# A four-sequence transformer sandwich on one core: the last feed-forward network's pieces moved two half steps later, and the expert tiles' bias halves prepared four half steps earlier

## The chip, the core and the metric

The kernel runs on one core of a Trainium2 chip. The core has five engines that each run their own list of instructions in order and meet through semaphores: TensorE (PE: matrix products and transposes, results in PSUM), VectorE (DVE), ScalarE (ACT), GpSimd (POOL), and SyncE (SP), which here only starts DMAs. The metric is the device time of one execution in microseconds (us); lower is better. Before the change three runs gave 828.93, 829.1 and 826.94 us, median 828.93.

## The reference

The input is four sequences of 512 tokens with 128 features, all float32. Four stages follow each other, each of the form x = x + norm(stage(norm(x))):

```python
x = x + norm(attention_0(norm(x)))      # causal, 16 heads, learned bias by distance
x = x + norm(ffn_0(norm(x)))            # down(silu(gate(x)) * up(x)), 384 hidden, int weights
x = x + norm(attention_1(norm(x)))      # 16 heads, projections by quaternion algebra
x = x + norm(experts(norm(x)))          # 8 experts, top 2 per token, 512 hidden, tanh-gelu
```

The last one computes for each token the softmax of 8 router scores, takes the two largest, runs those two experts (`h = gelu(x @ w1[e] + b1[e])`, `y = h @ w2[e] + b2[e]`) and sums the two `y` by their probabilities. The kernel is to return the same four sequences of 512 x 128.

## The kernel before, in words

**Stages.** Every sequence b goes through named stages, each written as one Python generator per engine. H is the head of the first attention, A that attention, F the feed-forward network and the projections of the second attention, S the spreading of its queries and keys through device memory, Q the second attention, N the norm and router behind it, X the expert products by tiles for sequences 0 to 2 (tokens sorted by expert, 15 tiles of 128 rows), C the sum of the two experts of each token, D the dense form of the experts for the last sequence.

**Order.** The function `plan` (line 64) writes the order by hand. There are six rounds of 64 half steps. In round r the first attention works on sequence r, F on r - 1, Q on r - 2. In every half step Q has one piece, and the table of `put(r, first, stage, b, n, every)` calls puts n pieces of a stage from half step `first` on. Each engine's program is what its generators yield piece by piece in this order, so each engine's order is fixed before the run. A piece of one stage that waits for a semaphore holds up every later piece of every stage on that engine.

**Round 4.** This is where the change is. No first attention is left to fill the engines. What runs is Q of sequence 2 (one chunk each half step), F of sequence 3 (the last FFN), X of sequence 0, and the ends of N 0 and start of N 1.

- Q: in each half step PE computes one chunk of scores (line 1821, keys of one of 4 head groups times queries, 128x512), into one of two banks, and ACT takes its exponential (line 975). Chunk i waits for the exponential of chunk i - 2. Every fourth half step PE multiplies four exponentiated chunks with the values (line 1836); it does so behind the chunk of half step 17, 21, 25 and so on. After a whole head group DVE copies the result (`late`, signal `outT2_ready`, line 1069), PE turns it (line 1700), and DVE divides it by the sums (lines 1242 and 1243, `attn2_ready`). PE's next values product waits for that division, as it writes the same bank.
- F: pieces 0 to 4 are the output projection and norm (DVE ends them with `xn`, line 1136). Piece 5 is the first turn: PE transposes `xn` (line 1537) and ACT copies it to `xnT`. Pieces 7 to 18 are three rounds of gate product (line 1759), tanh on ACT (line 938), a product on DVE (line 1288), up product (line 1768, in a bank of its own in the last FFN) and a second product on DVE (line 1299, signal `up_apart_used`, for which the next up product waits). Pieces 19 and 20 are the two halves of the down projection (line 1777). Pieces 20 to 24 are the second norm on DVE. Piece 25 is the second turn, again line 1537; it is put by a `put` of its own at half step 39.
- X: in piece j PE transposes the rows of tile j (line 1882), DVE copies them (`probsT`, line 1069, signal `xgT_ready`), PE multiplies the bias and up weights of tile j - 1 (lines 1894 and 1897), ACT squares and takes tanh (lines 1024 and 1008), DVE combines (lines 1453 and 1437), PE does the down product of tile j - 3 (line 1909), and DVE adds its bias (line 1445). POOL copies the weights of the tile's expert (lines 752 to 761, signal `wc_ready`) and may be four tiles ahead.
- Ahead of the first tile of sequence 0, X prepares the biases: SP loads `b1` and `b2`, POOL clears `b1_two` and builds `b1_pick`, and DVE splits `b1` into a rounded half and a rest (three instructions, lines 1421 to 1425, signal `b1_ready`). POOL's first weight copy waits for `b1_ready`.

The turns, products and copies through bank 7 of PSUM (`bank7`) take turns by the counters `b7_full` and `b7_free`, in the order of `plan`.

## Time and profile before

| | before |
|---|---|
| runs | 828.93, 829.1, 826.94 us |
| the profiled execution's own time | 829.26 us |
| its span, first to last instruction | 827.1 us |
| PE busy | 714.4 us, 86% |
| PE weight loads | 491.1 us, 59% |
| ACT busy | 487.8 us, 59% |
| DVE busy | 415.5 us, 50% |
| POOL busy | 178.9 us, 22% |
| mean granted clock of PE | 0.958 of 2.4 GHz |

How to read it: about 2.2 us of the execution's own time lie outside the span. PE is the engine that is busy most, and the chain that ended last runs over PE from 734 us on, so PE has no wait there. Before that, PE's waits are short and many. The change touches only round 4, which lies between about 496 us and 580 us of the span.

### The profile page before, as it was taken

To read this page: it belongs to the slowest core of one execution; us is meant where nothing else is said; L and a number is where in the kernel's file an instruction comes from. 1 tells how busy PE (TensorE), PEld (TensorE's weight loads), DVE (VectorE), ACT (ScalarE), POOL (GpSimd) and SP (SyncE) were. 2 spreads that over 40 slices of the span, in tenths; PEclk is the share of its full clock that TensorE was granted. 3 is DMA by queue.
4 is the path that set the end of the run, shared out by engine and by line. 5 is a ranking of instruction groups with operands and counts; after the bars stand their busy time and mean duration, and the time that the engine had idled before them with its cause. 6 is when DMAs were issued, how large, how long until landed. Compare 5 with 4: busy or idle time off the path is not lost. (4 is left out here: it accounts for less than half of the span.)

```text
span 827.1 us, 20028 instructions
## 1 busy us (share of the span) xinstructions
PE 714.4 (86%) x7633; PEld 491.1 (59%) x7633; DVE 415.5 (50%) x1391; ACT 487.8 (59%) x1075; POOL 178.9 (22%) x307
## 2 busy tenths in 40 slices
PE   5779998999889999888999986888896879689996
PEld 3557775666645656655566653465662657367875
DVE  3344626484254384225355566474775655561147
ACT  3465575476667587766858754548653556455531
POOL 7100120000100000010100005033316287044430
PEclk9998999999899999999999999989997999989998
DMA  4610310000600100421000322000331021111110
GB/s 118 213 15 5 158 8 6 5 2 15 182 6 17 17 2 1 135 67 17 3 17 2 108 73 75 20 20 23 122 97 52 23 74 47 29 36 36 36 45 26
DMA packets 72354, 40.36 MB, mean 49 GB/s; under 512 B 42726, under 2 KB 62140, under 8 KB 72132
## 3 DMA queue, kind: packets, MB, share of 16 engines
q1 hardware_dynamic: 70468, 35.81, 15.6%
q0 software_dynamic: 1536, 3.15, 1.3%
q8 instruction: 61, 1.00, 0.5%
q14 instruction: 33, 0.27, 0.1%
q10 hardware_dynamic: 256, 0.13, 0.1%
HBM read 20.98 MB, written 17.96 MB: 47 GB/s over the span
## 5 line engine op out<-in xcount | busy, mean ns | idle before, releaser
L975 ACT ACTIVATE late<-ps 128x512 f32<-128x512 f32 x256 | 150.8, 604 | 133.7 <-PE ps L1821 132.0
L1257 DVE TENSOR_REDUCE neg_max<-ps 128x2 f32<-128x32 f32 (+31 forms) x128 | 90.3, 706 | 158.3 <-PE ps L1665 153.3
L1821 PE MATMUL ps<-q_heads,k_parts 128*128 128x512 f32 x256 | 131.1, 530 | 15.5 <-ACT late L975 12.6
L815 ACT ACTIVATE probsT<-ps 128x128 f32<-128x128 f32 (+3 forms) x271 | 103.1, 429 | 68.2 <-PE ps L1680 48.3
L901 ACT ACTIVATE probs<-ps,neg_max 128x16 f32<-128x16 f32 (+31 forms) x256 | 110.3, 493 | 15.9 <-DVE neg_max L1257 15.3
L1680 PE MATMUL ps<-ident,probs 128*128 128x128 f32 x640 | 97.5, 283 | 11.0 <-ACT probs L901 10.7
L679 POOL TENSOR_TENSOR q_wide<-qT,eighth_mask 128x1024 f32<-128x1024 f32 x16 | 31.3, 1956 | 285.2 <-PE ps L1665 159.5
L1680 PEld LDWEIGHTS ps<-ident,probs 128*128 128x128 f32 x640 | 75.9, 143 | 28.3 <-ACT probs L901 15.8
L1821 PEld LDWEIGHTS ps<-q_heads,k_parts 128*128 128x128 f32 x256 | 47.9, 195 | 66.2 <-ACT late L975 42.8
L1836 PE MATMUL ps<-late,v_two 128*9 128x512 f32 x512 | 70.8, 627 | 9.6 <-DVE late L1243 7.9
L1658 PE MATMUL ps<-kT_two,q_wide 64*64 64x262 f32 (+16 forms) x1024 | 74.3, 356 | 4.2 <-DMA q_rel<-q_by_token 2.3
L1661 PE MATMUL ps<-toep,q_rel 64*64 64x262 f32 (+16 forms) x1024 | 71.4, 341 | 0.0
L752 POOL COPY probsT<-w1T 128x512 f32 x45 | 28.8, 641 | 136.1 <-DVE probsT L1445 74.9
L1909 PE MATMUL ps<-probsT 128*128 128x128 f32 x360 | 50.3, 285 | 1.1 <-DVE probsT L1445 1.1
L1897 PEld LDWEIGHTS ps<-probsT 128*128 128x128 f32 x360 | 49.2, 202 | 3.0 <-issue 1.4
L1658 PEld LDWEIGHTS ps<-kT_two,q_wide 64*64 64x64 f32 x1024 | 32.7, 140 | 30.4 <-issue 22.8
L1897 PE MATMUL ps<-probsT 128*128 128x128 f32 x360 | 50.2, 285 | 0.0
L1909 PEld LDWEIGHTS ps<-probsT 128*128 128x128 f32 x360 | 46.4, 201 | 3.3 <-issue 3.2
L725 POOL DMA_INDIRECT x_by_expert<-xn,row_no x24 | 23.4, 974 | 107.7 <-DVE row_no L1408 101.6
L1661 PEld LDWEIGHTS ps<-toep,q_rel 64*64 64x64 f32 x1024 | 41.2, 141 | 8.6 <-issue 1.0
L1693 PE MATMUL ps<-probsT,v_two 128*9 128x128 f32 x1280 | 41.1, 286 | 0.3 <-issue 0.3
L1035 ACT ACTIVATE late<-ps,b1T 128x512 f32<-128x512 f32 x32 | 22.0, 688 | 29.7 <-PE ps L1920 29.7
(274 smaller groups left out, 1144.9 us busy)
## 6 DMA issues: line engine op xcount, KB each, us to landing
k_parts<-k_half SPq DMA_DIRECT2D x16, 256.0 KB, 3.1
q_parts<-q_half SPq DMA_DIRECT2D x16, 256.0 KB, 3.8
k_parts<-k_parts SPq DMA_DIRECT2D x16, 256.0 KB, 3.0
q_heads<-q_parts SPq DMA_DIRECT2D x64, 64.0 KB, 1.9
x_by_expert<-q_heads SPq DMA_DIRECT2D x3, 960.0 KB, 5.8
probsT<-x_by_expert SPq DMA_DIRECT2D x45, 64.0 KB, 1.8
y_by_expert<-probsT SPq DMA_DIRECT2D x45, 64.0 KB, 1.5
q_rel<-q_by_token SPq DMA_DIRECT2D x128, 8.0 KB, 2.4
```

What stands on the lines that cost most here:

```text
L815: return nc.scalar.activation(o, i, ACT.Copy)
L901: nc.scalar.activation(probs[:, k, 0:L], ps[:, k, 0:L], ACT.Exp, bias=neg_max[:, n % 4, o:o + 1]).then_inc(exp_ready.sem, 1)
L975: nc.scalar.activation(head_probs[:, i % SLOTS, :], ps[:, banks[i % len(banks)], :], ACT.Exp).then_inc(e2_ready.sem, 1)
L1257: nc.vector.tensor_reduce(neg_max[:, n % 4, :], ps[:, k:k + OCT, 0:QS * (n + 1)], axis=AXX, op=ALU.max, negate=True).then_inc(max_ready.se ...
L1658: mm(bank[:, nears[z]:ends[z]], q_wide[rows, t % 2, blocks[z], :, :], kT[rows, nears[z]:ends[z]], start=(not nears[z]), stop=False, skip_g ...
L1661: mm(bank[:, nears[z]:ends[z]], q_rel[rows, t % 2, blocks[z], :, :], toep[rows, S - ends[z] + nears[z]:S], start=False, stop=False, skip_g ...
L1680: last = nc.tensor.transpose(ps[:, turned_bank(b, n, o), c * P:(c + 1) * P], probs[:, k, c * P:(c + 1) * P], ident[:])
L1693: last = mm(ps[32 * g:32 * g + D + 1, AM, k * P:(k + 1) * P], v_two[:, b % 2, c, h, :], probsT[:, h // HO, c, h % HO::HO, :], start=(c == ...
L1821: mm(ps[:, banks[i % R], :], k_parts[:, hg, kc * P:(kc + 1) * P], q_heads[:, hg % 2, g, :], start=True, stop=True).then_inc(s2_ready.sem, 1)
L1836: last = mm(ps[32 * g:32 * g + D + 1, QV, :], v2_two[:, b % 2, kc, hg * GH + g, :], head_probs[:, (GH * j + g) % SLOTS, :], start=(kc == 0 ...
L1897: last = mm(ps[:, 1 + m % 2, k * P:(k + 1) * P], wc[:, m % 4, k * P:(k + 1) * P], xgT[:, m % 2, :], start=(b == BY_GELU), stop=True, skip_ ...
L1909: last = mm(ps[:, AM, 0:P], hb[:, n % 3, m * P:(m + 1) * P], wc[:, (b * NT + n) % 4, W1 + m * P:W1 + (m + 1) * P], start=(m == 0), stop=(m ...
```

## The change

Two edits in the table, and four new `yield`s.

1. In the last round but one (`a == B`) the F pieces 5 to 24 start at half step 18 and no longer at 16. Pieces 0 to 4 (from half step 8) and 25 to 36 (from 39) stay.
2. X of sequence 0 gets one piece more, at half step 26. The engines' generators have a `yield` between the preparation of the biases and the first tile, so the preparation falls into the new piece and the tiles stay at half step 30, 32 and so on. PE and ACT have nothing to prepare and yield at once.

```diff
--- before.py
+++ after.py
@@ -102,7 +102,7 @@
                 put(r, 40 + late, "F", f, 12)
             else:
                 put(r, 8, "F", f, 5)
-                put(r, 16, "F", f, 20)
+                put(r, 18, "F", f, 20)
                 put(r, 39, "F", f, 12)
             if a == 0:
                 put(r, 1, "W", 0, 46)
@@ -118,6 +118,7 @@
             if q - 1 == 1:
                 put(r, 51, "N", 1, 5)
                 put(r, 59, "N", 1, 15)
+                put(r, 26, "X", 0, 1)
                 put(r, 30, "X", 0, NX, 2)
             if q - 1 == 2:
                 put(r, 10, "N", 2, 5)
@@ -584,6 +585,7 @@
                         sp.dma_start(b1_in2[row:row + MF], b1.rearrange("e (m f) -> m e f", m=MF)).then_inc(ld_b, 16)
                     sp.dma_start(b2_rep, b2.rearrange("(a e) d -> a e d", a=1).broadcast_to([P, NE, P])
                                  ).then_inc(ld_b, 16)
+                    yield
                 sp.wait_ge(scattered.sem, scattered.at(b + 1, 0))
 
                 def load(j):
@@ -737,6 +739,7 @@
                         step(pool.affine_select(out=pick, in_=pick, compare_op=ALU.not_equal, fill=1.0, base=-row,
                                                 pattern=[[-1, MF], [0, P]], channel_multiplier=1))
                     pool.tensor_copy(b1_pick[:], hv[:, 0, :]).then_inc(b1_zero, 1)
+                    yield
                     pool.wait_ge(ld_b, 3 * 16)
                     pool.wait_ge(b1_ready, 3)
                 pool.wait_ge(tiles_ready.sem, tiles_ready.at(b, 1))
@@ -998,6 +1001,8 @@
                 yield
 
             def by_expert(b):
+                if b == 0:
+                    yield
                 for j in range(NX):
                     if j < NT and b == BY_GELU:
                         act.wait_ge(xT_ps.sem, xT_ps.at(b, j + 1))
@@ -1424,6 +1429,7 @@
                     nc.vector.tensor_tensor(out=b1_two[GR:GR + MF], in0=b1_in2[GR:GR + MF],
                                             in1=b1_two[GR:GR + MF].bitcast(f32), op=ALU.subtract
                                             ).then_inc(b1_ready, 1)
+                    yield
                 for j in range(NX):
                     if j < NT and b != BY_GELU:
                         dve.wait_ge(xT_ps.sem, xT_ps.at(b, j + 1))
@@ -1874,6 +1880,8 @@
                 yield
 
             def by_expert(b):
+                if b == 0:
+                    yield
                 for j in range(NX):
                     if j < NT:
                         pe.wait_ge(xg_in[j % 3], 16 * (b * (NT // 3) + j // 3 + 1))
```

What this does to the engines' lists: POOL's and SP's lists are the same, instruction by instruction. On ACT two exponentials more stand ahead of the copy of `xnT`, and two fewer between the last tanh and the first tile's square. PE and DVE change as follows. In these lists `q_heads,k_parts` is a chunk of scores, `late,v2_two` the values product, `ident,xn` the turn, `ident,late` the turn of the head group, and the line numbers of the changed kernel are 5 to 8 higher.

PE, from half step 16 of round 4 on, before:

```order
L1821 MATMUL ps<-q_heads,k_parts 128x512 [waits e2_ready,q_spread1,k_spread1]
L1537 MATMUL ps<-ident,xn 128x128 [waits xn_ready,b7_free]
L1537 MATMUL ps<-ident,xn 128x128 [waits xn_ready] x3
L1821 MATMUL ps<-q_heads,k_parts 128x512 [waits e2_ready]
L1836 MATMUL ps<-late,v2_two 9x512 [waits e2_ready]
L1836 MATMUL ps<-late,v2_two 9x512 x3
L1821 MATMUL ps<-q_heads,k_parts 128x512 [waits e2_ready]
L1759 MATMUL ps<-xnT,wgT 128x512 [waits b7_free]
L1821 MATMUL ps<-q_heads,k_parts 128x512 [waits e2_ready]
L1700 MATMUL ps<-ident,late 128x128 [waits outT2_ready]
L1700 MATMUL ps<-ident,late 128x128 x3
L1821 MATMUL ps<-q_heads,k_parts 128x512 [waits e2_ready]
```

PE, the same twelve rows of its list with the change:

```order
L1827 MATMUL ps<-q_heads,k_parts 128x512 [waits e2_ready,q_spread1,k_spread1]
L1827 MATMUL ps<-q_heads,k_parts 128x512 [waits e2_ready]
L1842 MATMUL ps<-late,v2_two 9x512 [waits e2_ready]
L1842 MATMUL ps<-late,v2_two 9x512 x3
L1827 MATMUL ps<-q_heads,k_parts 128x512 [waits e2_ready]
L1543 MATMUL ps<-ident,xn 128x128 [waits xn_ready,b7_free]
L1543 MATMUL ps<-ident,xn 128x128 [waits xn_ready] x3
L1827 MATMUL ps<-q_heads,k_parts 128x512 [waits e2_ready]
L1706 MATMUL ps<-ident,late 128x128 [waits outT2_ready]
L1706 MATMUL ps<-ident,late 128x128 x3
L1827 MATMUL ps<-q_heads,k_parts 128x512 [waits e2_ready]
L1765 MATMUL ps<-xnT,wgT 128x512 [waits b7_free]
```

Two chunks and the values product now stand ahead of the turn, and the gate product stands behind the turn of the head group.

DVE, the three rounds of the last FFN's products; `b1_two` are the bias halves and the last row the first tile's copy, before:

```order
L1299 SCALAR_TENSOR_TENSOR hid<-hid,ps 128x512 [waits up_apart_ps,b7_free]
L1288 SCALAR_TENSOR_TENSOR hid<-hid,ps 128x512 [waits ge_ready]
L1299 SCALAR_TENSOR_TENSOR hid<-hid,ps 128x512 [waits up_apart_ps,b7_free]
L1288 SCALAR_TENSOR_TENSOR hid<-hid,ps 128x512 [waits ge_ready]
L1299 SCALAR_TENSOR_TENSOR hid<-hid,ps 128x512 [waits up_apart_ps,b7_free]
L1069 CAST b1_two<-kT_far_two 4x1024 [waits b1_zero,ld_b]
L1069 CAST b1_two<-kT_far_two 4x1024
L1424 TENSOR_TENSOR b1_two<-kT_far_two,b1_two 4x1024 [waits b1_ready]
L1069 COPY probsT<-ps 128x128 [waits xT_ps]
```

DVE, the same stretch with the change:

```order
L1304 SCALAR_TENSOR_TENSOR hid<-hid,ps 128x512 [waits up_apart_ps,b7_free]
L1293 SCALAR_TENSOR_TENSOR hid<-hid,ps 128x512 [waits ge_ready]
L1074 CAST b1_two<-kT_far_two 4x1024 [waits b1_zero,ld_b]
L1074 CAST b1_two<-kT_far_two 4x1024
L1429 TENSOR_TENSOR b1_two<-kT_far_two,b1_two 4x1024 [waits b1_ready]
L1304 SCALAR_TENSOR_TENSOR hid<-hid,ps 128x512 [waits up_apart_ps,b7_free]
L1293 SCALAR_TENSOR_TENSOR hid<-hid,ps 128x512 [waits ge_ready]
L1074 COPY probsT<-ps 128x128 [waits xT_ps]
L1304 SCALAR_TENSOR_TENSOR hid<-hid,ps 128x512 [waits up_apart_ps,b7_free]
L1074 COPY probsT<-ps 128x128 [waits xT_ps]
```

The bias halves moved from behind the sixth product to between the third and the fourth, and the first tile's copy now stands ahead of the sixth.

DVE, further on, around the copy of the next head group (`COPY late`) and the second norm (`BN_STATS` to `x_all`), before:

```order
L1128 TENSOR_TENSOR root<-root 128x4 [waits dve_chain]
L1129 SCALAR_TENSOR_TENSOR y_rstd<-root 128x4 [waits dve_chain]
L1069 COPY late<-ps 128x512 [waits av2_ps,dve_chain]
L1147 SCALAR_TENSOR_TENSOR x_all<-ps,y_rstd,x_all 128x128 x4
L1105 BN_STATS stats<-x_all 128x6 [waits dve_chain]
L1105 BN_STATS stats<-x_all 128x6 x3
```

DVE, the same copy and what surrounds it with the change (`COPY probsT` is a tile's rows, the last three rows of the list belong to tiles 2, 0 and 1):

```order
L1459 SCALAR_TENSOR_TENSOR probsT<-probsT,ps 128x512 [waits hb_ready]
L1074 COPY late<-ps 128x512 [waits av2_ps]
L1110 BN_STATS stats<-ps 128x6 [waits b7_full]
L1110 BN_STATS stats<-ps 128x6 x3
L1074 COPY spare<-ident 128x1 [waits dve_chain]
L1114 BN_AGGR y_moments<-stats 128x2 x4
L1074 COPY probsT<-ps 128x128 [waits xT_ps,dve_chain]
L1443 SCALAR_TENSOR_TENSOR probsT<-probsT,ps 128x512 [waits tanh_ready]
L1459 SCALAR_TENSOR_TENSOR probsT<-probsT,ps 128x512 [waits hb_ready]
```

The copy of the head group stood behind the whole first chain of root steps of the second norm and now stands ahead of the norm's first instruction.

## Rows read from the trace of the kernel before

**Rows 1.** PE's waits, 511 to 556 us: who waited for whom, us, times, longest.

```profile
PE ps L1537 <- DVE xn L1136: 3.6, 1, 3.6
PE ps L1882 <- DVE probsT L1069: 1.9, 1, 1.9
PE ps L1894 <- POOL probsT L761: 1.7, 1, 1.7
PE ps L1700 <- DVE late L1069: 1.6, 1, 1.6
PE ps L1836 <- DVE late L1243: 1.3, 1, 1.3
```

**Rows 2.** Timeline of PE, 510 to 525 us: start, us, engine, line, operation, idle before.

```profile
510.84 0.47 PE L1821 MATMUL ps<-q_heads,k_parts 128*128 128x512 f32 x1 [0.54 <-ACT late L975]
...
514.88 1.15 PE L1537 MATMUL ps<-ident,xn 128*128 128x128 f32 x4 [3.57 <-DVE xn L1136]
...
516.39 1.90 PE L1836 MATMUL ps<-late,v_two 128*9 128x512 f32 x8
...
523.20 1.04 PE L1836 MATMUL ps<-late,v_two 128*9 128x512 f32 x8 [1.29 <-DVE late L1243]
...
524.18 0.51 PE L1821 MATMUL ps<-q_heads,k_parts 128*128 128x512 f32 x1
```

**Rows 3.** Page, costliest groups: exponentials of the second attention on ACT.

```profile
L975 ACT ACTIVATE late<-ps 128x512 f32<-128x512 f32 x256 | 150.8, 604 | 133.7 <-PE ps L1821 132.0
```

**Rows 4.** Timeline of DVE, 514 to 535 us, columns as in rows 2.

```profile
514.39 1.12 DVE L1136 TENSOR_SCALAR xn<-x_all,moments,rstd 128x128 f32<-128x128 f32 x4
...
518.43 0.69 DVE L1069 COPY late<-ps 128x512 f32<-128x512 f32 x1 [2.00 <-PE ps L1836]
...
532.07 1.39 DVE L1069 CAST b_two<-kT_far_two 4x1024 fp32r<-4x1024 f32 x2
...
533.49 1.21 DVE L1424 TENSOR_TENSOR b_two<-kT_far_two,b_two 4x1024 fp32r<-4x1024 f32 x1
```

**Rows 5.** Windows: PE, PEld, DVE, ACT, POOL busy, granted clock, DMA share, GB/s.

```profile
511.30:514.90 3.60, 0.03 (x2) 0.05 (x1) 3.29 (x11) 0.60 (x1) 2.43 (x5) 1.00 0.44 153
514.90:519.00 4.10, 4.10 (x15) 1.55 (x16) 2.03 (x6) 1.24 (x3) 0.00 (x0) 0.58 0.34 116
546.40:550.80 4.40, 4.24 (x18) 3.89 (x19) 4.05 (x18) 1.23 (x2) 0.00 (x0) 0.50 0.05 15
550.80:555.70 4.90, 4.90 (x32) 2.95 (x32) 2.56 (x7) 2.31 (x4) 1.66 (x4) 0.82 0.10 27
```

**Rows 6.** Timeline of POOL, the first tile's weights.

```profile
535.75 0.61 POOL L752 COPY probsT<-w1T 128x512 f32 x1 [21.61 <-issue]
...
537.10 0.30 POOL L761 COPY probsT<-q_wide 128x128 f32 x1
```

**Rows 7.** Timeline of DVE, 535 to 551 us: the second norm.

```profile
535.59 0.89 DVE L1105 BATCH_NORM_STATS2 stats<-ps 128x6 f32<-128x128 f32 x4 [0.56 <-PE ps L1777]
...
542.83 0.69 DVE L1069 COPY late<-ps 128x512 f32<-128x512 f32 x1
...
549.15 1.11 DVE L1136 TENSOR_SCALAR xn<-x_all,moments,rstd 128x128 f32<-128x128 f32 x4
```

**Rows 8.** Timeline of PE: the second turn of `xn`.

```profile
555.69 0.60 PE L1537 MATMUL ps<-ident,xn 128*128 128x128 f32 x4
```

**Rows 9.** Timeline of DVE: the same operation beside POOL's copies and alone.

```profile
541.20 0.53 DVE L1121 TENSOR_TENSOR root<-root 128x4 f32<-128x4 f32 x1
...
548.17 0.16 DVE L1122 SCALAR_TENSOR_TENSOR root<-root 128x4 f32<-128x4 f32 x1
```

**Rows 10.** Timeline of PE, 565 to 577 us.

```profile
565.76 0.47 PE L1894 MATMUL ps<-b_pick,b_tile 128*128 128x512 f32 x1 [1.03 <-DVE probsT L1437]
...
571.68 0.47 PE L1894 MATMUL ps<-b_pick,b_tile 128*128 128x512 f32 x1 [1.06 <-DVE probsT L1437]
...
576.11 1.76 PE L1794 MATMUL ps<-hid,same_part 128*128 128x512 f32 x2 [1.94 <-ACT hid L954]
```

## Prediction

> **What bounds the kernel now.** I read the page first: PE is busy 86% of the span and its other time is many short waits. Then I read PE's waits in round 4 only, since the lists of all engines are the same outside it. Five waits are long there, 3.6, 1.9, 1.7, 1.6 and 1.3 us, 10.1 us together, four of them for DVE and one for POOL [rows 1]. The timeline places them. The longest stands ahead of the first turn of `xn`, from 511.31 to 514.88 us [rows 2]: PE had computed the chunk of half step 16 and then stood before the turn, with ready chunks queued behind it. DVE only began `xn` at 514.39 [rows 4]. Last I read the granted clock in windows: it is 1.00 through the wait, 0.58 over the 4.1 us behind it, then 0.50 from 546.4 to 550.8 and 0.82 from 550.8 to 555.7 [rows 5]. So two stretches ran partly at 1.2 GHz, each behind a long wait. PE, in its order, is the path; DVE sets when it may go on.
>
> **The method.** I follow the chunks through the new lists with durations of the old rows, from 511.2 us, where nothing has changed yet, to the chunk behind the second turn. Before, the second turn starts at 555.69 [rows 8] and that chunk 0.36 later, at 556.05. Behind it all lists are the same, so I let its gain reach the end.
>
> **First turn, two half steps later.** The exponential that the next chunk needs is done at about 511.2 (an exponential takes 0.60 us [rows 3]). PE now computes a chunk (0.34 us), the values product (523.20 to 524.18, so 0.98 [rows 2]) and a chunk, and arrives at the turn at 512.9. DVE's chain to `xn` is not touched, so the turn still starts at 514.9. The wait is 2.0 instead of 3.6: -1.6 us, and this work no longer stands behind the turn, where the same values product took 1.83 at the low clock (516.39 to 518.22).
>
> Is the clock still low behind a wait of 2.0? At 576.11 it fell in a wait of 1.94 [rows 10], so I take it as low again, for as long as before. The other end is a clock that stays at 2.4 GHz, which gains 0.7 more: only two chunks and the turn of the head group stand in that stretch now, and two of their waits (for DVE's copy and ACT's `xnT`) hide part. Before, the low stretch cost about 0.42 / 0.5 x 4.1 / 2 = 1.7 us [rows 5], now 0.7: -1.0 us.
>
> The Trainium skill, "TensorE: Matmul & The Clock Gate", section "What's actually happening", has the low clock as the default that sustained activity lifts. By that alone the work put into the wait could keep the clock high, and the sum would be 0.7 us better; the 1.94 us wait in this trace speaks against it.
>
> **The division of the head group.** DVE copied the head group only at 518.43, having waited 2.0 us for the values product behind the turn [rows 4]. That product is now done before `xn` is. DVE copies at 515.5, straight behind `xn` (514.39 + 1.12), PE turns it at 516.4, DVE divides by about 518.0, ahead of the product with tanh in its list. PE reaches the next values product at 518.9. The wait of 1.3 [rows 1] goes: -1.3.
>
> ACT's table load for tanh moves with the pieces and now has two exponentials more ahead of it. I estimate 0.7 us less waiting for exponentials around it; this is the weakest term, bounds 0 to -1.5.
>
> **Bias halves between the third and the fourth product.** They take 1.39 + 1.21 = 2.6 us of DVE [rows 4] and begin at about 524.6 instead of 532.07. What is queued behind them is the second product on `up_apart_used`, for which PE's third up product waits. They end at 527.3, the product at 527.9. PE would come to that up product at 527.2: a new wait, +0.7. Then the sixth product has the first tile's copy ahead of it: the down projection waits +0.45. Bounds for both together: 0 if DVE is 1.2 us sooner, 2.6 if the whole split is exposed.
>
> **What it buys on POOL.** POOL's and SP's lists do not change. POOL waits for `b1_ready`: it began 535.75, 1.05 us behind the split's end (533.49 + 1.21 = 534.70), and had the first tile's weights at 537.4 [rows 4, 6]. With the split done at 527.3 the weights are there at 530.0. PE asks for them at about 531.5. The wait of 1.7 goes: -1.7. POOL makes a tile's weights in 1.65 us, so tiles 1 to 3 are there too (531.6, 533.2, 534.8).
>
> **Second norm.** Before, the head group's copy at 542.83 [rows 7] stood behind the norm's root steps, and the third tile's copy behind the norm's update: waits of 1.6 and 1.9 [rows 1]. Now the first copy stands ahead of the norm: -1.6. The third tile's copy comes ahead of the root steps: -1.9. With both gone PE is not idle twice within 3 us and the second low stretch goes. It was 4.4 us at 0.50 and 0.18 / 0.5 x 4.9 = 1.8 us more [rows 5], PE busy 6.0 of it: -3.0.
>
> Now the norm stands later, in front of other things. The division comes behind the first root chain: the values product of half step 37 waits +0.6. The copy of the fourth tile comes behind the update and its statistics (2.4 us, of which the statistics are 0.89 [rows 7]): +1.4, and +0.45 for the combining step that follows it. The second turn has no wait before [rows 8]; its half step is the same while the norm starts two later, so it waits for `xn`: DVE comes to `xn` at about 546.2, PE to the turn at 545.7, and the first quarter of `xn` is ready at 546.6: +0.9.
>
> The rows show a price on this side. A root step takes 0.53 us beside POOL's copies and 0.16 alone [rows 9]. POOL's fifth tile may now fall on the second root chain. For two or three such steps the turn is late by 0.7 to 1.1 more; for all nine, 3.3 more.
>
> The Trainium skill, "SBUF — State Buffer", has VectorE and GpSimd share one port pair that one of them holds for a whole instruction; its section "SBUF: two separate sides" speaks against this change, as POOL now copies where DVE is late. By it every root step beside a copy would wait a full copy, and the sum would be up to 3 us worse; the trace agrees in size, with 0.53 against 0.16, for single steps only.
>
> **The sum.** Gone: 1.6 + 1.0 + 1.3 + 0.7 + 1.7 + 1.6 + 1.9 + 3.0 = 12.8. New: 0.7 + 0.45 + 0.6 + 1.85 + 0.9 = 4.5. Net -8.3 us: the chunk behind the second turn is at 547.7 instead of 556.05. The profiled execution took 829.26 us (span 827.1 and about 2.2 outside), so 821.0; on the median of 828.93 it is 820.6. I take 820.8.
>
> **Rivals.**
>
> *B, the norm gives half of it back (about 825).* From the split to the second turn DVE's new list has hardly a place where it would stand idle. If it needs from the end of the down projection to `xn` what it needed before, 535.59 to 549.15, 13.6 us [rows 7], then with the projection done at 534.9 `xn` starts at 548.5 and the turn at 549.0, 6.7 us ahead of 555.69. A wait of over 3 us ahead of the turn puts the clock down behind it, as at 514.88 [rows 2, 5]: 1.7 back. Root steps beside POOL or a wholly exposed split take up to 1.5 more. That leaves 3.5 to 5 gained. For it: DVE's own waits stand in that chain. Against: 2.3 us of the 13.6 were a wait for a tile that POOL had late.
>
> *C, the change does not do what it says (about 828).* The lists move only DVE's split and two F pieces' worth of PE; POOL and SP still start when they are let. If what waits is merely passed on (each half step costs what ACT's two-bank ring lets through), only the 1.6 of the first turn stays and part of that is lost in the new waits: 0 to 1.6 gained. For it: ACT sits between all chunks. Against: ACT's exponential takes 0.60 [rows 3], while the 23 half steps from 511.2 to 556.05 take 1.95 each.
>
> *D, slower (about 832): the tile rounds close into a loop.* With the weights early, a tile's round runs PE, ACT's square, DVE, ACT's tanh, DVE, and back to PE. From 565.76 to 571.68 such a round of two half steps took 5.9 us, each with a wait of 1.0 for DVE [rows 10]. If the rounds from half step 32 to 40 all run so, with DVE's norm in every loop, they take 4 x 5.9 = 23.6 from 529.3, which is 552.9, 2.8 ahead of before. PE is at work for 4.9 of the 5.9. If its waits put the clock down for one and a half of the four rounds, these take 4.9 - 1.0 = 3.9 more each, 5.9 in all: 558.8 for the turn, 3.1 late, so 832.4. It decides from 6.6 us a round on. For it: the clock fell twice in this region before [rows 5]. Against: the 5.9 us rounds have table loads of ACT in them, which do not come before half step 41.
>
> **Chances.** Forecast 0.62, of its own range 817.5 to 823.5 (the clock stays high at the first turn and once more near 576, where a wait of 1.94 now comes at another moment: 0.7 + 1.7 + a little below; all open prices at their far ends above). B 0.19, C 0.08, D 0.08, and 0.03 for something else, of either sign. A change under 0.3% (2.5 us) can't be told from none by a measurement of this kernel. B lies on the faster side but for a small part; so faster 0.81, within 0.10, slower 0.09. The range 817 to 826.5 leaves out C, D and a little at the low end.
>
> **What would show it.** In the changed profile: the wait ahead of the first turn 2.0 and not 3.6; the values product behind the next head group without a wait; POOL's first weights near 528 and no wait of the first bias product for POOL; a wait of about 0.7 for DVE ahead of the third up product; no clock of 0.5 between 540 and 550; the second turn at 546 to 548 with a wait of 0.5 to 1.5 for `xn`; the same lag of 8 us from there to the end. It is wrong if the second turn stands later than 550, or if the lag shrinks behind half step 40: then waits further on are set by something that does not move with PE.

## The result, and the profile after

The changed kernel took 823.01 us (median of 20 runs), the kernel before 828.06 us beside it (20 runs). The ratio is 0.9945 with a 95% interval of 0.993 to 0.9961: about 4.6 us faster. One of the changed kernel's 20 runs fell into a slower state, 1001.85 us at a mean granted clock of 0.655, and the ratio leaves it out. Timed once more with other runs it was 823.58 against 827.78 us, ratio 0.9942 (0.9919 to 0.9966). The forecast was 820.8 us and a gain of 8.3. The direction holds, the time lies in the range, and the gain is little more than half of what was forecast.

The profiled execution took 820.48 us (span 818.3), 8.8 us less than the one of before. But 3.5 of the 8.8 us are there already when half step 16 begins, at 507.33 us instead of 510.84 [rows 2], ahead of everything that the change touches. So all times below are counted from the chunk of half step 16 in their own profile. From there to the end the kernel needed 316.2 us before and 311.0 now, which is 5.3.

The line numbers of the changed kernel are 3 to 8 higher than those of before. The page's busy times and its line on the exponentials [rows 3] hardly move; PE had 714.4 us, now 709.1, and it has less low clock in them:

```profile
PE 709.1 (87%) x7633; PEld 488.7 (60%) x7633; DVE 415.5 (51%) x1391; ACT 486.9 (60%) x1075; POOL 178.0 (22%) x307
...
L978 ACT ACTIVATE late<-ps 128x512 f32<-128x512 f32 x256 | 150.5, 603 | 128.1 <-PE ps L1827 126.3
```

PE's waits from 505 to 552 us (who for whom, us, times, longest), to be held against [rows 1]:

```profile
PE ps L1543 <- DVE xn L1141: 2.8, 2, 1.7
PE ps L1890 <- DVE probsT L1074: 1.3, 1, 1.3
PE ps L1783 <- DVE hid L1304: 0.6, 1, 0.6
PE ps L1827 <- ACT late L978: 0.5, 1, 0.5
PE ps L1902 <- DVE probsT L1443: 0.5, 2, 0.3
PE ps L1842 <- DVE late L1248: 0.4, 1, 0.4
```

The wait for POOL is gone, and the waits for the head group's copy (L1700 before) and its division with it. L1543 is the turn: 1.7 us are the first turn, 1.1 the second, which had no wait before. The timeline of PE places them:

```profile
511.35 1.01 PE L1543 MATMUL ps<-ident,xn 128*128 128x128 f32 x4 [1.72 <-DVE xn L1141]
...
513.77 2.07 PE L1765 MATMUL ps<-xnT,wgT 128*128 128x512 f32 x2
516.20 1.14 PE L1842 MATMUL ps<-late,v_two 128*9 128x512 f32 x8
...
525.35 1.12 PE L1774 MATMUL ps<-xnT,wuT 128*128 128x512 f32 x2
...
527.66 1.58 PE L1783 MATMUL ps<-wdT,hid 128*128 128x128 f32 x12 [0.60 <-DVE hid L1304]
...
538.56 1.05 PE L1842 MATMUL ps<-late,v_two 128*9 128x512 f32 x8 [0.39 <-DVE late L1248]
...
541.30 0.30 PE L1890 MATMUL ps<-ident,probsT 128*128 128x128 f32 x1 [1.26 <-DVE probsT L1074]
541.89 0.48 PE L1902 MATMUL ps<-b_pick,b_tile 128*128 128x512 f32 x1 [0.29 <-DVE probsT L1443]
...
545.50 1.00 PE L1543 MATMUL ps<-ident,xn 128*128 128x128 f32 x4 [1.12 <-DVE xn L1141]
...
547.54 1.91 PE L1905 MATMUL ps<-probsT 128*128 128x128 f32 x8
549.24 1.70 PE L1917 MATMUL ps<-probsT 128*128 128x128 f32 x8
```

Read it as the forecast's list. The row of the third up product (525.35) shows no wait, but its weight load, which PE makes ahead of a product, waited 0.26 us for DVE:

```profile
525.35 0.30 PEld L1774 LDWEIGHTS ps<-xnT,wuT 128*128 128x128 f32 x2 [0.26 <-DVE hid L1304]
```

The down projection waits 0.60, the values product of half step 37 waits 0.39, the fifth tile's transposes 1.26 and its bias product 0.29, the second turn 1.12. The two rows from 547.54 on are eight products each of 128x128 in 1.91 and 1.70 us; with a high clock such a row is 1.05. The granted clock in windows (PE, PEld, DVE, ACT, POOL busy, clock, DMA share, GB/s; compare [rows 5]) shows why:

```profile
513.00:516.40 3.40, 3.40 (x11) 1.29 (x13) 0.91 (x3) 2.69 (x5) 0.00 (x0) 0.50 0.01 3
...
540.70:545.60 4.90, 2.89 (x20) 2.43 (x20) 4.55 (x18) 1.82 (x3) 1.65 (x4) 1.00 0.10 27
...
547.20:550.70 3.50, 3.50 (x18) 3.40 (x18) 2.16 (x5) 1.78 (x4) 2.13 (x4) 0.52 0.14 37
```

PE runs at 1.2 GHz from 513.0 to 516.4 and from 547.2 to 550.6, and is busy all that time. The second stretch stands behind the second turn, where the forecast had none.

DVE and POOL (timelines). The bias halves are the rows at 521.94 and 523.36, POOL's first weights the pair behind:

```profile
511.89 0.68 DVE L1074 COPY late<-ps 128x512 f32<-128x512 f32 x1
...
521.94 1.39 DVE L1074 CAST b_two<-kT_far_two 4x1024 fp32r<-4x1024 f32 x2
523.36 1.22 DVE L1429 TENSOR_TENSOR b_two<-kT_far_two,b_two 4x1024 fp32r<-4x1024 f32 x1
...
531.75 0.69 DVE L1074 COPY late<-ps 128x512 f32<-128x512 f32 x1
533.25 0.89 DVE L1110 BATCH_NORM_STATS2 stats<-ps 128x6 f32<-128x128 f32 x4 [0.81 <-PE ps L1783]
...
536.05 0.16 DVE L1121 TENSOR_SCALAR root<-y_moments 128x4 f32<-128x4 f32 x1
...
543.38 0.52 DVE L1126 TENSOR_TENSOR root<-root 128x4 f32<-128x4 f32 x1
...
545.01 1.12 DVE L1141 TENSOR_SCALAR xn<-x_all,moments,rstd 128x128 f32<-128x128 f32 x4
```

```profile
525.62 0.61 POOL L755 COPY probsT<-w1T 128x512 f32 x1 [15.01 <-issue]
...
526.97 0.30 POOL L764 COPY probsT<-q_wide 128x128 f32 x1
```

**Where the time went, by marks.** A chunk of scores stands in every half step, so its start is a mark that all kernels share. The table has the start of chunks, from that of half step 16, and in brackets what is gained on the kernel before. At half step 35 and at 40 both kernels have the same work behind them. "41" is the first chunk behind the low clock of 547.2. Half step 60 stands at 607.1 us in the profile of before (510.84 + 96.25), so round 4 goes on well behind the 580 us that the text on the profile gives.

| profile | 35 | 40 | 41 | 60 | 80 | to the end |
|---|---|---|---|---|---|---|
| before | 30.70 | 45.21 | 47.58 | 96.25 | 122.78 | 316.23 |
| the change | 27.11 (3.6) | 38.93 (6.3) | 43.36 (4.2) | 91.21 (5.1) | 117.59 (5.2) | 310.96 (5.3) |
| the change again | 27.00 (3.7) | 38.84 (6.4) | 41.65 (5.9) | 89.70 (6.6) | 115.57 (7.2) | 313.83 (2.4) |
| pieces only | 30.57 (0.1) | 42.39 (2.8) | 45.19 (2.4) | 93.35 (2.9) | 119.11 (3.7) | 313.77 (2.5) |
| halves only | 29.01 (1.7) | 41.55 (3.7) | 43.90 (3.7) | 91.87 (4.4) | 117.76 (5.0) | 316.06 (0.2) |
| halves at 20 | 26.91 (3.8) | 38.74 (6.5) | 43.08 (4.5) | 90.96 (5.3) | 117.49 (5.3) | 310.65 (5.6) |
| two waits filled | 27.00 (3.7) | 38.83 (6.4) | 41.64 (5.9) | 89.92 (6.3) | 115.63 (7.2) | 310.31 (5.9) |
| three filled | 25.86 (4.8) | 37.69 (7.5) | 40.50 (7.1) | 88.42 (7.8) | 113.87 (8.9) | 310.52 (5.7) |
| ten filled | 25.87 (4.8) | 37.71 (7.5) | 40.52 (7.1) | 88.50 (7.8) | 112.79 (10.0) | 307.32 (8.9) |
| rest from 40 | 26.67 (4.0) | 37.67 (7.5) | 41.32 (6.3) | 91.66 (4.6) | 117.47 (5.3) | 316.43 (-0.2) |

### The profile page after: what moved, and what is told of

The parts are those of the page before. It is cut to its first block and busy times, and to the rows that moved or that the text cites. A ratio compares the mean times of both kernels' runs of the same rounds, so it can differ in the third digit from the quotient of the medians.

```text
span 818.3 us, 20027 instructions
## 1 busy us (share of the span) xinstructions
PE 709.1 (87%) x7633; PEld 488.7 (60%) x7633; DVE 415.5 (51%) x1391; ACT 486.9 (60%) x1075; POOL 178.0 (22%) x307
## 3 DMA queue, kind: packets, MB, share of 16 engines
q0 software_dynamic: 1536, 3.15, 1.3%
## 5 line engine op out<-in xcount | busy, mean ns | idle before, releaser
L1686 PE MATMUL ps<-ident,probs 128*128 128x128 f32 x640 | 96.7, 281 | 11.8 <-ACT probs L904 11.5
L1842 PE MATMUL ps<-late,v_two 128*9 128x512 f32 x512 | 68.3, 606 | 8.7 <-DVE late L1248 7.0
```

The costliest lines, as they stand in the source:

```text
L1686: last = nc.tensor.transpose(ps[:, turned_bank(b, n, o), c * P:(c + 1) * P], probs[:, k, c * P:(c + 1) * P], ident[:])
L1842: last = mm(ps[32 * g:32 * g + D + 1, QV, :], v2_two[:, b % 2, kc, hg * GH + g, :], head_probs[:, (GH * j + g) % SLOTS, :], start=(kc == 0 ...
```

## The experiments

**Each edit alone.** Only the move of the F pieces: piece "X 0" at half step 26 and the five `yield`s of the engines are taken out (there are five, SP's, POOL's, ACT's, DVE's and PE's; the text on the change counts four).

```diff
-                put(r, 26, "X", 0, 1)
                 put(r, 30, "X", 0, NX, 2)
```

> Only the F pieces are moved (half step 18); the bias halves stay with the first tile at half step 30. I measure inside one profile, from the start of the chunk of half step 16 to that of half step 40 and to that of half step 60: before 45.2 and 96.3 us, with the whole change 38.9 and 91.2. Theory A (the first turn's wait, the division and the head group's copy are the gain, and the halves are worth about 1 us): the halves now stand ahead of the sixth product, so the down projection waits about 1.5 us for VectorE and the first bias product 0 to 0.3 for GpSimd; 40.0 and 92.3, the whole run 3.5 us faster than before. Theory B (the two edits are worth as much each, since GpSimd's late weights were a wait of 1.7): 42 and 94, run 2 us faster.

Measured: 825.27 us, ratio 0.9984 (0.9959 to 1.0009); chunk 40 at 42.4 and chunk 60 at 93.4. B is nearer. The interval holds 1, so by the runs alone this edit could be worth nothing. With the pieces moved alone, the bias halves fall between the fifth product and the first tile's copy, and the down projection behind them waits. Three rows of the timelines (DVE, then PE) and a window show it:

```profile
528.07 1.39 DVE L1069 CAST b_two<-kT_far_two 4x1024 fp32r<-4x1024 f32 x2
529.49 1.22 DVE L1424 TENSOR_TENSOR b_two<-kT_far_two,b_two 4x1024 fp32r<-4x1024 f32 x1
```

```profile
531.89 2.50 PE L1777 MATMUL ps<-wdT,hid 128*128 128x128 f32 x12 [2.74 <-DVE hid L1299]
...
531.80:535.80 4.00, 3.91 (x19) 3.84 (x20) 0.29 (x1) 0.00 (x0) 4.00 (x10) 0.57 0.02 7
```

A wait of 2.74 us, and the twelve products behind it take 2.50 at a clock of 0.57, not 1.58. That is why nothing is gained by half step 35 (0.1).

Only the bias halves early, the F pieces from half step 16 as before:

```diff
-                put(r, 18, "F", f, 20)
+                put(r, 16, "F", f, 20)
```

> Only the bias halves are moved ahead (half step 26); the F pieces stay at half step 16. Theory A: the first turn still waits 3.6 us, GpSimd's wait of 1.7 goes, and the head group's copy and the third tile's copy still wait behind the norm; 43.5 and 94.6 us, run 1.7 us faster than before. Theory B (the edits are worth the same): 42 and 94, run 2.3 faster. Theory C: the 1.7 us only moves to the next wait for VectorE; 45 and 96, run within 0.5 us of before.

Measured: 825.0 us, ratio 0.9975 (0.9956 to 0.9995); chunk 40 at 41.6, chunk 60 at 91.9. In the profile this is better than all three; the runs, 2.1 us faster, lie between A and B. By half step 35 it gains 1.7, just POOL's wait of 1.66. Behind that PE's long waits are still there (timeline; the first is the fifth tile, the last the values product):

```profile
543.52 0.30 PE L1890 MATMUL ps<-ident,probsT 128*128 128x128 f32 x1 [1.94 <-DVE probsT L1074]
...
548.01 1.05 PE L1842 MATMUL ps<-late,v_two 128*9 128x512 f32 x8 [1.41 <-DVE late L1248]
```

but the clock stays at 1.00 from 542 to 556, where it was down for 6.8 us before. At half step 40 the two edits add up: 2.8 and 3.7 are 6.5, both together gave 6.3 and 6.4. At half step 35 they do not: 0.1 and 1.7 against 3.6, for with the pieces alone the wait of 2.74 us stands there, and with both it does not. In timed runs they gave 1.3 and 2.1 us (3.4, with intervals of 2 us either way), both together 4.6.

**Bias halves earlier still.** The new piece at half step 20.

```diff
-                put(r, 26, "X", 0, 1)
+                put(r, 20, "X", 0, 1)
```

> The changed kernel, but the bias halves at half step 20, where VectorE was idle for 3.3 us ahead of the first tanh product. If the wait of 0.6 us ahead of the down projection comes from the halves (my theory), it goes, and the second and third products come 0.5 to 0.9 sooner: 38.0 and 90.5 us, run 0.5 to 1 us faster than the changed kernel. If the wait comes from the first tile's copy and the tanh, nothing changes: 38.9 and 91.2.

Measured: 822.73 us, ratio 0.9945 (0.9926 to 0.9964), chunk 40 at 38.7. DVE does the halves from 514.57 on, where it has nothing else, and POOL begins the first weights at 518.25 and not 525.62, but the down projection waits as long as before:

```profile
528.00 1.58 PE L1783 MATMUL ps<-wdT,hid 128*128 128x128 f32 x12 [0.60 <-DVE hid L1304]
```

So the 0.6 us do not come from the split. The first tile's copy stands ahead of the sixth product in both (526.63 to 526.92 in the changed kernel) and can be part of it; no run tests that. The halves at 26 are not free, though: from chunk 30 to chunk 31, where the third up product stands, PE takes 1.23 us here and 1.43 in the changed kernel, and chunk 40 is as much earlier (38.74 against 38.93). It is the 0.26 us of the weight load above.

**Waits filled with useless work.** PE computes 128x512 products whose results are overwritten, in the score bank that is free, so that it is not idle: 4 ahead of the first turn, 3 ahead of the fifth tile, 3 ahead of the second turn. The rest of the kernel is the changed one.

```diff
+            def keep_on(chunk, n):
+                if n:
+                    pe.wait_ge(e2_ready.sem, e2_ready.at(2, chunk - 1))
+                for _ in range(n):
+                    mm(ps[:, quat_banks(2)[chunk % 2], :], k_parts[:, chunk // 16, 0:P],
+                       q_heads[:, chunk // 16 % 2, 0, :], start=True, stop=True)
...
+                if b == LAST:
+                    keep_on(19, 4)
                 fill("F", b, 5)
```

> The changed kernel with products of no use (4 of 128x512 ahead of the first turn, 3 ahead of the fifth tile, 3 ahead of the second turn), written to the scores' bank that the next chunk overwrites, placed in waits of 1.7, 1.3 and 1.1 us. They add work and remove nothing. Theory 'clock': the 2 us that my sum was too large at half step 40 and the 2 us lost by half step 41 are low clock behind these waits. With TensorE at work in them the granted clock stays 1.00 from half step 16 to 45: 37.7 to half step 40 and 88.0 to half step 60, run 1.5 to 3 us faster than the changed kernel. Rival 'VectorE': what was lost is VectorE's lateness, and the clock falls where the waits are anyway: 38.9 to 39.5 and 91.2 or more, run the same or slower than the changed kernel.

Measured: 821.9 us, ratio 0.9953 (0.9933 to 0.9973). The stretch behaves as the clock theory says, in this window from half step 16 to behind the second turn:

```profile
509.20:554.50 45.30, 41.73 (x241) 25.26 (x242) 30.89 (x99) 27.15 (x47) 14.68 (x33) 1.00 0.15 45
```

The first turn starts no sooner than in the changed kernel (4.01 against 4.02 us behind half step 16), yet chunk 35 is 1.2 us earlier: that is what the low clock behind the first turn costs in the changed kernel. That stretch is in all eight profiles without the four products ahead of the first turn, from 4.2 to 5.7 us behind half step 16, and in neither of the two with them. Chunk 41 follows chunk 40 by 2.8 us and not 4.4: 1.6 for the second. But the whole kernel is no faster than with the change alone (ratio 0.9945), where the clock theory had 1.5 to 3 us. In the profile 8.9 us are gained by half step 80 and 3.1 given back by half step 100, at low clock.

**The change once more, and three variants beside it.** The changed kernel, unedited:

> The changed kernel once more, with a new profile, as the yardstick for the three beside it. All times are from the start of the chunk of half step 16. In its first profile the chunk of half step 40 stood at 38.9, that of 60 at 91.2 (before: 45.2 and 96.3). If what the change gives is fixed by the order of the lists, this profile shows 38.9 +- 0.3 and 91.2 +- 0.3 again, and the clock is low for 3.4 us within 1 us of the same two places (5.7 and 39.8). If the low clock comes at random times, the places move and 91.2 moves by 1 or more. Ratio 0.9945 as before, 0.993 to 0.996.

Measured: ratio 0.9942. Chunk 40 stands at 38.84, within 0.1. All of PE's waits up to there are the same to 0.1 us. But chunk 60 moved by 1.5 us. This is PE's second turn and what follows (timeline, then the window behind it):

```profile
547.86 1.01 PE L1543 MATMUL ps<-ident,xn 128*128 128x128 f32 x4 [1.13 <-DVE xn L1141]
...
549.73 1.05 PE L1905 MATMUL ps<-probsT 128*128 128x128 f32 x8
550.62 1.06 PE L1917 MATMUL ps<-probsT 128*128 128x128 f32 x8
...
548.40:551.40 3.00, 2.79 (x20) 2.38 (x21) 2.93 (x9) 2.18 (x4) 1.15 (x2) 1.00 0.15 42
```

The wait is 1.13 us, it was 1.12; the clock stays at 1.00, it was 0.52. The same program with the same waits has the low clock in one execution and not in the other. In this one it fell instead at 569.9, and for 10.2 us from 665.5 on, near the end of a wait of 2.62 us:

```profile
666.27 0.77 PE L1902 MATMUL ps<-b_pick,b_tile 128*128 128x512 f32 x1 [2.62 <-issue]
...
665.00:675.80 10.80, 8.80 (x36) 7.92 (x37) 2.37 (x5) 2.48 (x5) 9.39 (x18) 0.53 0.15 43
```

which gave 3.7 us back at half steps 96 to 100. The first profile had the same wait (2.61) at a clock of 1.00. Neither theory in the expectation is quite right: the first low stretch came at the same place, the second did not.

The waits ahead of the fifth tile and the second turn filled, the one ahead of the first turn not (the edit is against the kernel with three waits filled):

```diff
-                if b == LAST:
-                    keep_on(19, 4)
                 fill("F", b, 5)
```

> The changed kernel with three useless 128x512 products in the wait ahead of the fifth tile's transposes and three in the wait ahead of the second turn, and none ahead of the first turn. Theory 'the low clock behind the second turn costs 2 us and these waits bring it': the first low stretch stays as in the changed kernel, the second goes, the chunk of half step 41 follows that of 40 by 2.8 and not 4.4 us, and half step 60 stands at 89.3 to 89.8 instead of 91.2. Rival 'the fill ahead of the first turn did it all' (it alone moved every later stretch): 4.4 us stays between 40 and 41 and 91.2 stays.

Measured: 821.96 us, ratio 0.994 (0.9916 to 0.9964); 2.8 us from chunk 40 to 41, chunk 60 at 89.9. By its numbers the theory is nearly met, but the repeat above has 2.8 and 89.7 without any filling, so this profile does not tell them apart.

Ten waits filled (again against the kernel with three), the seven new ones in the next round (values products of the last sequence, the second sequence's first tile, the turn of `xn` and the product behind the ranks):

```diff
+                    if b == LAST and i in (5, 21, 37, 53):
+                        keep_on(i + 1, 4 if i == 5 else 2, LAST)
...
+                if b == 2:
+                    keep_on(19, 4, LAST)
                 fill("N", b, 7)
```

> The three filled waits of the earlier experiment, and useless 128x512 products in seven more waits of the next round: ahead of the values product of each head group of the last sequence (4, 2, 2, 2), of the tile transposes that wait for a DMA (3), of the turn of xn (4) and of the product behind the ranks (3). Theory 'the gain of the filled waits was given back by low clock in the last round but one's successor': with these waits filled too, fewer than three low stretches are left between 80 and 200 us behind half step 16 (there were five stretches, 20.4 us of low clock in all after half step 16 up to 230), the end stands at 305 to 307 us behind half step 16 instead of 310.5, and the time is 816 to 819. Rival 'the useless products cost what the clock gives': the end stands at 310 to 311, the time is that of the changed kernel, 822 +- 1.

Measured: 821.26 us (7 runs), ratio 0.9923 (0.9896 to 0.9951). The profile is close to what the theory has: two low stretches and not five up to 200 us, 307.3 us to the end (305 to 307 expected), 8.9 us gained. The runs show 6.4 us gained, and their median lies in the rival's range (822 +- 1) and not in the theory's (816 to 819). The median is 2.3 us below that of the changed kernel beside it, but the two intervals overlap, so that it beats the changed kernel is not shown. PE is busy for 716.3 us here, 7 more than with the change, and the kernel is no slower for it: the useless products lie in waits.

The second turn and the ten pieces behind it one half step later:

```diff
-                put(r, 39, "F", f, 12)
+                put(r, 40, "F", f, 12)
```

> The changed kernel with the second turn of xn and the ten pieces behind it one half step later (from 40). Theory 'three waits in a row': the low clock behind the second turn comes from the waits of 1.26, 0.29 and 1.12 us ahead of it; one half step later xn is there, the 1.12 goes, the clock stays high, and the chunk of half step 48 stands at 59.7 instead of 61.6, that of 60 at 89.3 instead of 91.2, 2 us faster. Rival 'the pieces now stand in the same half steps as the tiles': the tanh table loads and the products of the tiles meet, the ring of two score banks runs dry, and what is won at the turn is lost by half step 48: 61.1 to 62.1, and 90.7 to 91.7 at 60, the same time as the changed kernel.

Measured: 827.94 us, ratio 1.0004 (0.9983 to 1.0025): 4.4 us slower than the changed kernel beside it, which is all of the gain and more than even the rival had. The wait for `xn` is gone. (Its chunk 40 is not comparable, as the turn now stands behind it.) But the pieces that write `hid` on ACT now share half steps with the tiles' tanh. ACT loads a table six times up to half step 60, as in the changed kernel, but two loads now stand behind each other ahead of the first of these pieces. ACT's timeline, then PE's:

```profile
555.48 1.28 ACT L950 ACT_TABLE_LOAD   x1
556.77 1.28 ACT L1013 ACT_TABLE_LOAD   x1
...
560.12 0.70 ACT L957 ACTIVATE hid<-ps,qbias_col 128x512 f32<-128x512 f32 x1
```

```profile
560.88 2.08 PE L1800 MATMUL ps<-hid,same_part 128*128 128x512 f32 x2 [2.56 <-ACT hid L957]
...
568.44 1.12 PE L1796 MATMUL ps<-xnT,w_quat 128*128 128x512 f32 x2 [1.28 <-ACT hid L962]
...
573.77 1.12 PE L1800 MATMUL ps<-hid,same_part 128*128 128x512 f32 x2 [1.61 <-ACT hid L957]
...
579.94 1.16 PE L1805 MATMUL ps<-w_quat,xnT 128*128 128x128 f32 x8 [1.28 <-ACT hid L962]
```

Four waits for ACT, 6.7 us together, where the repeat of the changed kernel has one of 1.9 for ACT and three of 1.0 to 1.2 for DVE. That the order of the table loads is the reason is read from these rows; no run tests it alone. At half step 60 this kernel is 2.0 us behind the repeat of the changed one (91.66 against 89.70), though it was level with it at 48 (60.1 against 59.9). The rest of the 4.4 us does not come from these waits. In its profile this kernel is level with the first profile of the changed one at half step 80 (117.47 against 117.59) and 5.5 us behind it at the end. Most of that goes between half steps 80 and 96: 39.5 us at a clock of 0.83 against 35.3 us at 0.90, with the same work in the lists. The mean clock of its runs, below, points the same way.

**The clock in the runs without a profile.** Each timed run has its mean granted clock beside it. In 63 runs of the kernel before, taken with these experiments, the clock went from 0.948 to 0.970, and a straight line through them has 4.6 us less for each 0.01 more (correlation -0.75). The mean clock is 0.960 in these 63, 0.963 in 30 runs of the changed kernel, 0.969 in the 7 with ten waits filled, 0.958 in those of the rest from 40. By that line 1.6 of the 4.6 us of the change are clock and 3.0 are waits; and 2.6 of the 4.4 us that the rest from 40 loses are clock. The line is a fit, and no experiment sets the clock and leaves the rest alone, so this split is an estimate.

## Why the prediction was right, and where it was wrong

**The mechanism** is as forecast: PE in its order is the path, DVE sets when it goes on, and both edits shorten what PE stands before. Each alone gives a part, at half step 40 the two add up, and what the lists decide is the same in both profiles of the changed kernel to about 0.1 us.

**First turn.** Forecast 2.0 us of wait, measured 1.72. The division's wait went, as forecast (516.20, no wait). The term for the low clock is the one that was mis-sized. I had 0.7 us of cost now, since two waits would hide part of it. The stretch ran from 513.0 to 516.4 and PE was busy in all of it, for it fell on the gate product (2.07 us; a later one is 1.02). The three filled waits put the cost at 1.2. Of the "-1.0" at most half is there. The reading that it was taken from, a clock that fell in the wait of 1.94 [rows 10], was too firm: before, the clock was still 1.00 when the wait ended at 576.11 and 0.50 from 576.5 on, and behind the same wait it is 1.00 in the first profile of the changed kernel and 0.50 in the repeat (569.9 to 573.3). For ACT's table load (-0.7), the term called weakest, no row shows a gain: the table load now stands at 514.48, and PE's chunk of half step 21 was what ACT waited for.

**Bias halves.** Forecast 2.6 us of DVE from 524.6, which is 521.1 in the time of this profile (3.5 less); they came at 521.94 and took 2.61. They cost 0.2 at the third up product (forecast 0.7), and the down projection waits 0.60 (forecast 0.45), which the experiment with the halves at 20 shows not to be theirs. POOL: forecast 528 and 530.0, in this profile's time 524.5 and 526.5, measured 525.62 and 527.27; no wait for it, as forecast.

At half step 35 my terms come to 5.15 (4.6 + 1.7 - 1.15); 3.6 was measured. With the two terms above at 0.5 and 0, the first wait at 1.85 and the new waits at 0.8, my sum is 1.85 + 1.3 + 0.5 + 1.7 - 0.8 = 4.55. The last 0.9 us I can't place in full. It is not the low clock: with three waits filled the clock is 1.00 up to here, the sum without its cost would be 1.2 more, 5.75, and 4.8 was measured, so the same 0.9 is missing. Part of it is a wait that my working does not have. The gate product stands behind fewer products than before, and waits for ACT's copy of `xnT`. In the kernel with three waits filled (PE's timeline):

```profile
515.61 1.12 PE L1774 MATMUL ps<-xnT,wgT 128*128 128x512 f32 x2 [0.24 <-ACT xnT L818]
```

The rest stays open.

**Second norm.** The copy of the head group (531.75) stands ahead of the norm, and the waits of 1.6 and 1.9 are gone. The second low stretch of before is gone too: at half step 38 the gain is 10.0, 6.4 more than at 35, for which 1.6 + 1.9 + 3.0 - 0.6 = 5.9 was forecast. Then the new waits: 1.26 + 0.29 at the fifth tile (forecast 1.4 + 0.45) and 1.12 at the second turn (forecast 0.9). From half step 38 to 40 3.7 went, for which 2.75 was forecast. From 35 to 40 forecast 3.15, measured 2.7.

What sets the second turn is DVE alone: from the first statistics of the second norm (533.25) to `xn` (545.01) it is never idle, so the waits of PE in between cost nothing more. In the forecast's time `xn` starts at 548.5 and not at 546.2. Of these 2.3 us, 1.8 lie ahead of the norm, as the down projection ends at 536.7 and not at 534.9, the time that rival B's working used. The other 0.5 lie in DVE's chain, 11.8 us against the 11.3 from 534.9 to 546.2. Behind the turn come 0.4 us of pace: its four transposes took 1.00 us and not 0.60 [rows 8], as here they follow `xn` quarter by quarter. My sum had only the waits. It also does not agree with its own events: the first quarter of `xn` at 546.6 and 0.36 more make 547.0 for the chunk behind the turn, the sum says 547.7, and 549.8 was measured.

**Root steps beside POOL.** Four of the nine of the second chain fell beside its copies, at 0.49, 0.52, 0.20 and 0.21 us, the others took 0.16: 0.8 us, inside the 0.7 to 1.1 given. The Trainium skill, "SBUF — State Buffer", section "SBUF: two separate sides", has the port pair held for a whole instruction; in this trace two of the four steps lost 0.33 and 0.36 us, which could be the rest of a copy of 0.61 us, and the other two 0.04 and 0.05. None lost a whole copy, and little of the 3 us that the rule could have cost is there.

**"I let its gain reach the end."** This is the step that failed worst. At half step 40 the gain was 6.3, 2.0 short of 8.3. From there on it should have stayed, and a lag that shrinks behind half step 40 was named as a sign of being wrong. It was 4.2 one half step later in one profile and 5.9 in the other, then 5.1 and 6.6, and 5.3 and 2.4 at the end. I expected no low clock between 540 and 550 and took none for behind the second turn; in the first profile there was one from 547.2 on (550.7 in the forecast's time), which is rival B's mechanism (1.7 back, measured 1.6), behind waits of 1.3, 0.3 and 1.1 us and not behind one of 3. I had treated low clock as something that a given wait brings or does not. The repeat shows that it is not: the same 1.1 us wait is followed by 0.52 in one execution and 1.00 in the other, the same 2.6 us wait by 1.00 and 0.53. So the forecast counted one low stretch as surely gone (3.0) and one as surely cheaper (1.0), while taking none for what was new. Of 4.0 us forecast from the clock, the line above gives about 1.6.

The Trainium skill, "TensorE: Matmul & The Clock Gate", section "What's actually happening", says that the default is the low clock, that activity releases it, and that the number of products at the low clock at a kernel's start differs from run to run. The trace agrees with the second: with the three waits filled the clock was 1.00 for 45 us. For the third it shows the like in mid-kernel, as the two profiles of one program differ there.

**The rivals.** C (the change does not do what it says) is out: each edit moves its marks alone. D (a loop of tile rounds) is out: half steps 32 to 40 took 19.6 us, not 23.6. B's forecast of 3.5 to 5 gained holds the measured 4.6, and it has the second turn right, 6.7 us sooner than before (38.2 us behind half step 16, not 44.9), with `xn` at 548.5. That is luck in part: it had the down projection 1.8 us too early and DVE's chain 1.8 too long (13.6, measured 11.8). It was wrong in the wait ahead of the turn, over 3 us against 1.12, as PE came late too. What it named rightly is the price behind the turn.

## What to carry to other kernels

Follow the marks that both kernels share, counted from the last one ahead of the change, and take two profiles: here, what agreed to 0.1 us was the order of the work, and what did not was the clock. Count low clock not as belonging to a wait but as a rate over the run, and give a gain from it a wide range; here, by the fit, 4.6 us for each 0.01 of mean clock. Look which engine is never idle ahead of a wait that one adds (here DVE for 11.8 us): waits of others inside that stretch cost nothing more. And before moving a stage off a wait look which engine's table loads it will share half steps with: here a wait of 1.1 us was removed and the kernel became 4.4 us slower, of which the waits for ACT show about 2.

## What the hardware showed that was not expected

- The same program, with the same waits to 0.1 us, ran the same sixteen products in 1.91 + 1.70 us in one execution and 1.05 + 1.06 in the other, by the granted clock (0.52 and 1.00).
- Useless products in waits keep the clock at 1.00 for 45 us, which saves 1.2 us behind the first turn. With ten waits filled the mean clock of the runs was 0.969 against 0.963, with 7 us more of PE work and no loss of time.
- A single profile of this kernel can be 3.7 us off in one place (half steps 96 to 100) with no edit at all, as the repeat shows. The profile of the halves alone had the same loss there, which is why its end shows 0.2 us gained and the timed runs 2.1.
